# Half steps on three banks in grouped attention, a warmed TensorE, and re-ordered loads in a stack of cross-attention layers

### Which function is being tuned?

```python
# L0: 32 query heads of 8 features, 8 key heads (grouped); 256 rows and 256 keys; mask added
q = hidden_state @ Wq + bq; k = encoder @ Wk + bk; v = encoder @ Wv + bv
scores = jnp.einsum('bkgld,bksd->bkgls', q, k) * scale + mask
out = jnp.einsum('bkgls,bksd->bkgld', jax.nn.softmax(scores, axis=-1), v)
x = layernorm(out @ Wo + bo + hidden_state) * gamma + beta
# L1: two "wide" cross attentions (16 heads of 128 features, one learned key and value), then an MLP
x = x + cross_attention(layernorm(x), ctx, wq1, ...)
x = x + cross_attention(layernorm(x), ctx, wq2, ...)
x = x + gelu(layernorm(x) @ w_fc1 + b_fc1) @ w_fc2 + b_fc2
# L2: attention with one head of 256 features.  L3: 16 heads of 16, queries from x, keys from ctx and x, MLP
```

### Which lines change?

Grouped attention goes in 32 half steps of two score tiles, with three single banks for scores and three for transposes, where whole steps used two pairs; ScalarE copies one half step of four and VectorE three. The sums' reciprocals are transposed as a full 128x128 tile, zeroed ahead. The load of the square root's table moves behind the last copies. 32 matmuls on the zeroed tile run on TensorE before the first job. The mask and all later tiles are queued only once `first_a` and `first_b` have landed. The second wide layer's value rows are loaded and prepared in grouped attention (and the first's one step sooner), and the weights of the layers behind are loaded in the second wide layer and not in the first.

```diff
@@ -656,12 +656,15 @@
     name = "gqa"
     J, G, FD = 4, 4, 8
     STEPS = 4 * J
+    HALVES = 2 * STEPS
     BLOCKS = KC * NT
-    SM = 3
-    PTS = 3
+    RING = 3
+    SM = 6
+    PTS = 6
+    WARMING = 32
     k.push()
-    psS = k.ps(f"{name}_psS", [P, 2, 2 * BANK])
-    psT = k.ps(f"{name}_psT", [P, 2, BANK])
+    psS = k.ps(f"{name}_psS", [P, RING, BANK])
+    psT = k.ps(f"{name}_psT", [P, RING, BANK])
...
     Vpad = k.sb(f"{name}_Vpad", [P, NT, KC * G, J, 32])
-    Sm = k.sb(f"{name}_Sm", [P, SM, 2 * BANK])
-    PT = k.sb(f"{name}_PT", [P, PTS, 2, BANK])
-    nmax = k.sb(f"{name}_nmax", [P, SM, G])
+    Sm = k.sb(f"{name}_Sm", [P, SM, BANK])
+    PT = k.sb(f"{name}_PT", [P, PTS, BANK])
+    nmax = k.sb(f"{name}_nmax", [P, SM, 2])
     sums = k.sb(f"{name}_sums", [P, 2, G * J])
-    rec = k.sb(f"{name}_rec", [P, G * J])
-    recT = k.sb(f"{name}_recT", [G * J, P])
+    rec = k.sb(f"{name}_rec", [P, P])
+    recT = k.sb(f"{name}_recT", [P, P])
...
-    ZEROS = {"sel": 1, "first q": 2, "v": 3}
-
-
-    S2, S3 = psS[:, 1, 0:BANK], psS[:, 1, BANK:2 * BANK]
-    T0, T1, C0, C1 = psT[:, 0], psT[:, 1], psC[:, 0], psC[:, 1]
-    JOBS = [("k", 0, T0, "dve", -1), ("q", 0, T1, "dve", -1), ("ks", 0, C0, "act", -1), ("ks", 1, S2, "dve", -1),
-            ("qs", 0, C1, "act", -1), ("qs", 1, S3, "dve", -1), ("q", 1, T1, "dve", -1), ("v", 0, T0, "dve", -1),
-            ("ks", 2, C1, "act", 0), ("qs", 2, C1, "dve", 1), ("ks", 3, C1, "act", 2), ("qs", 3, C1, "dve", 3)]
+    ZEROS = {"sel": 1, "rec": 2, "first q": 3, "v": 4}
+
+
+    S2 = psS[:, 2]
+    T0, T1, T2, C0, C1 = psT[:, 0], psT[:, 1], psT[:, 2], psC[:, 0], psC[:, 1]
+    JOBS = [("k", 0, T0, "dve", -1), ("q", 0, T1, "dve", -1), ("ks", 0, C0, "act", -1), ("ks", 1, T2, "dve", -1),
+            ("qs", 0, C1, "act", -1), ("qs", 1, S2, "dve", -1), ("q", 1, T1, "dve", -1), ("v", 0, T0, "dve", -1),
+            ("ks", 2, C1, "act", 1), ("qs", 2, C1, "dve", 3), ("ks", 3, C1, "act", 5), ("qs", 3, C1, "dve", 7)]
...
-    def act_copies(n):
-        return n % 2 == 1
+    def copier(m):
+        return "act" if m % 4 == 2 else "dve"
+
+    def copies(m):
+
+        return copied[copier(m)], len([x for x in range(m + 1) if copier(x) == copier(m)])
...
 
-            def score(n):
-                c, qt, j = place(n)
-                if n == 1:
-                    for last in (named("ks", 1), named("qs", 1)):
-                        pe.wait_ge(*freed_by(last))
+            def score(m):
+                (c, qt, j), half = place(m // 2), m % 2
+                if m >= RING:
+                    pe.wait_ge(maxed, 2 * (m - RING + 1))
+                if m == 2:
+                    pe.wait_ge(*freed_by(named("qs", 1)))
                 if qt == 0:
+                    i = 2 * c + half
                     for kind in ("ks", "qs"):
-                        for i in (2 * c, 2 * c + 1):
-                            pe.wait_ge(*freed_by(named(kind, i)))
+                        pe.wait_ge(*freed_by(named(kind, i)))
                     if (c, j) != (0, 0):
-                        pe.wait_ge(padded, 2 * (j + J * c))
-                if n >= 2:
-                    pe.wait_ge(maxed, G * (n - 1))
-                for g in range(G):
-                    ins = nc.tensor.matmul(psS[:, n % 2, g * S:(g + 1) * S], Qz[:, j, G * c + g, qt * P:(qt + 1) * P],
-                                           Kst[:, G * c + g, :], start=True, stop=True)
-                    if g % 2 == 1:
-                        ins.then_inc(scored, 1)
-
-            def turn(n):
-                for half in range(2):
-                    if n == 0:
-                        last = [x for x in JOBS if x[2] is (T1 if half else T0)][-1]
-                        pe.wait_ge(*freed_by(last))
-                    else:
-                        pe.wait_ge(pt_second if half else pt_first, n)
-                    pe.wait_ge(exped, G * n + 2 * half + 2)
-                    for x in range(4):
-                        at = (4 * half + x) * P
-                        ins = nc.tensor.transpose(psT[:, half, x * P:(x + 1) * P], Sm[:, n % SM, at:at + P], ident)
-                    ins.then_inc(turned, 1)
+                        pe.wait_ge(padded, 2 * (j - 1 + J * c) + half + 1)
+                for x in range(2):
+                    g = G * c + 2 * half + x
+                    ins = nc.tensor.matmul(psS[:, m % RING, x * S:(x + 1) * S], Qz[:, j, g, qt * P:(qt + 1) * P],
+                                           Kst[:, g, :], start=True, stop=True)
+                ins.then_inc(scored, 1)
+
+            def turn(m):
+                if m < RING:
+                    last = [x for x in JOBS if x[2] is (T0, T1, T2)[m]][-1]
+                    pe.wait_ge(*freed_by(last))
+                else:
+                    pe.wait_ge(*copies(m - RING))
+                pe.wait_ge(exped, 2 * m + 2)
...
+            pe.wait_ge(zeroed, ZEROS["rec"])
+            for i in range(WARMING):
+                nc.tensor.matmul(psS[:, 0, 0:P], rec[:, :], rec[:, :], start=True, stop=True)
             for job in jobs_at(-1)[0:6]:
                 make(job)
             score(0)
+            score(1)
             for job in jobs_at(-1)[6:]:
                 make(job)
-            score(1)
-            for n in range(STEPS):
-                if n + 2 < STEPS:
-                    score(n + 2)
-                for job in jobs_at(n):
+            score(2)
+            for m in range(HALVES):
+                if m + RING < HALVES:
+                    score(m + RING)
+                for job in jobs_at(m):
                     make(job)
-                if n >= 2:
-                    context_of(n - 2)
-                u = n // J - 1
-                if n % J == 1 and u >= 0:
+                if m % 2 == 0 and m >= 4:
+                    context_of(m // 2 - 2)
+                u = m // (2 * J) - 1
+                turn(m)
+                if m % (2 * J) == 2 and u >= 0:
                     turn_rec(u)
-                if n % J == 2 and u >= 0:
+                if m % (2 * J) == 4 and u >= 0:
                     spread_rec(u)
-                turn(n)
...
-            for n in range(STEPS + 2):
-                if n < STEPS:
-                    exponentials(n)
-                if n == STEPS:
-
-                    nc.scalar.activation(unused[:, :], ident[:, 0:1], ACT.Sqrt)
-                if n >= 2 and act_copies(n - 2):
-                    copy_turned(n - 2)
-                for job in jobs_at(n - 1)[:max(n, 0)]:
+            for m in range(HALVES + 2):
+                if m < HALVES:
+                    exponentials(m)
+                if m >= 2 and copier(m - 2) == "act":
+                    copy_turned(m - 2)
+                for job in jobs_at(m - 1)[:max(m, 0)]:
                     take(job)
...
+            nc.scalar.activation(unused[:, :], ident[:, 0:1], ACT.Sqrt)
...
-            def top(n):
-                qt = n // J % 2
-                if n >= SM:
-                    dve.wait_ge(turned, 2 * (n - SM + 1))
-                for g in range(G):
-                    if g % 2 == 0:
-                        dve.wait_ge(scored, 2 * n + g // 2 + 1)
-                    at = slice(g * S, (g + 1) * S)
-                    nc.vector.tensor_tensor_reduce(Sm[:, n % SM, at], psS[:, n % 2, at], mask[:, qt, :], -1.0, 3.4e38,
-                                                   ALU.add, ALU.min, nmax[:, n % SM, g:g + 1]).then_inc(maxed, 1)
-
-            def copy_turned(n):
-                if n >= PTS:
-                    dve.wait_ge(pv_done, n - PTS + 1)
-                for half in range(1 if act_copies(n) else 0, 2):
-                    dve.wait_ge(turned, 2 * n + half + 1)
-                    nc.vector.tensor_copy(PT[:, n % PTS, half], psT[:, half]).then_inc(pt_second if half else pt_first, 1)
+            def top(m):
+                qt = m // (2 * J) % 2
+                if m >= SM:
+                    dve.wait_ge(turned, m - SM + 1)
+                dve.wait_ge(scored, m + 1)
+                for x in range(2):
+                    at = slice(x * S, (x + 1) * S)
+                    nc.vector.tensor_tensor_reduce(Sm[:, m % SM, at], psS[:, m % RING, at], mask[:, qt, :], -1.0, 3.4e38,
+                                                   ALU.add, ALU.min, nmax[:, m % SM, x:x + 1]).then_inc(maxed, 1)
+
+            def copy_turned(m):
+                dve.wait_ge(turned, m + 1)
+                if m >= PTS:
+                    dve.wait_ge(pv_done, (m - PTS) // 2 + 1)
+                nc.vector.tensor_copy(PT[:, m % PTS], psT[:, m % RING]).then_inc(copied["dve"], 1)
...
                     dve.wait_ge(rec_turned, u)
-                nc.vector.reciprocal(rec[:, :], sums[:, u % 2, :]).then_inc(rec_ready, 1)
+                nc.vector.reciprocal(rec[:, 0:G * J], sums[:, u % 2, :]).then_inc(rec_ready, 1)
...
             zero(sel[:, 0:2 * G, :].bitcast(F32))
+            zero(rec[:, :])
             zero(Qz[:, :, 0:G, :].bitcast(F32))
...
```

(149 more changed lines are left out.)

### What did one profiled run look like?

One profiled execution on the slowest core, in us unless ns is written; L12 is line 12 of the kernel. 1 busy time (PEld: TensorE's weight loads), 2 busy tenths in 40 slices (PEclk: granted clock), 3 DMA queues, 4 the chain that ended last, 5 costly groups with the idle time before them and its releaser, 6 DMA issues. The chain is left out here.

```text
span 347.4 us, 6319 instructions; the slowest of 8 cores (339.5 to 347.4 us)
## 1 busy us (share of the span) xinstructions
PE 292.8 (84%) x2212; PEld 255.5 (74%) x2212; DVE 199.1 (57%) x544; ACT 190.7 (55%) x516; POOL 132.2 (38%) x187
## 2 busy tenths in 40 slices
PE   0777888869899999779788999999979897988756
PEld 0665766538799999768487999999868665765445
DVE  0389889454787676663448776677540123679330
ACT  7389888523565665453545665556553232487252
POOL 7173970021746662596247256661500200100000
PEclk9999999977999999998999999999999969999969
DMA  7996050034699999627325555600300000600000
GB/s 182 325 272 193 21 164 1 2 66 147 185 286 329 325 280 309 241 93 221 112 66 179 182 164 171 215 30 2 121 0 2 0 0 0 245 0 2 2 0 15
DMA packets 10512, 44.72 MB, mean 129 GB/s; under 512 B 1137, under 2 KB 2161, under 8 KB 9202
## 3 DMA queue, kind: packets, MB, share of 16 engines
q1 hardware_dynamic: 7618, 29.91, 28.2%
q0 software_dynamic: 2448, 13.63, 12.1%
q10 hardware_dynamic: 416, 0.79, 1.0%
HBM read 44.19 MB, written 0.13 MB: 128 GB/s over the span
## 5 line engine op out<-in xcount | busy, mean ns | idle before, releaser
L1611 ACT ACTIVATE wide_psS<-wide_psS,wide_nmax 128x257 f32<-128x257 f32 x64 | 28.5, 445 | 53.1 <-DVE wide_nmax L1665 53.1
L1331 POOL TENSOR_TENSOR wide_qkv<-wide_qkv_full,wide_qkv 128x768 fp32r<-128x768 f32 x22 | 40.0, 1841 | 3.2 <-DMA wide_qkv<-in_qkv 3.0
L1436 POOL TENSOR_TENSOR wide_v<-wide_v_full,wide_v 128x512 fp32r<-128x512 f32 x16 | 20.5, 1284 | 52.6 <-ACT wide_v L1605 52.6
L931 ACT ACTIVATE gqa_Sm<-gqa_Sm,gqa_nmax 128x256 f32<-128x256 f32 x64 | 31.9, 502 | 3.9 <-DVE gqa_nmax L1047 3.8
L1523 PE MATMUL wide_psS<-wide_qk 128*128 128x258 f32 x192 | 30.8, 294 | 3.2 <-issue 2.7
L1556 PE MATMUL wide_psO<-wide_wo,wide_ctxT 128*128 128x256 f32 x128 | 31.5, 391 | 0.0
L1546 PE MATMUL wide_psC<-wide_PT,wide_v 128*128 128x256 f32 x192 | 31.3, 299 | 0.0
L1665 DVE TENSOR_REDUCE wide_nmax<-wide_psS 128x1 f32<-128x257 f32 x64 | 24.2, 419 | 10.7 <-PE wide_psS L1523 10.7
L1648 DVE SCALAR_TENSOR_TENSOR wide_qk<-wide_psQ,first_a,wide_qk 128x512 fp32r<-128x512 f32 x32 | 23.9, 746 | 10.5 <-ACT wide_qk L1598 10.5
L1523 PEld LDWEIGHTS wide_psS<-wide_qk 128*128 128x128 f32 x192 | 26.0, 189 | 4.5 <-issue 3.1
L1598 ACT ACTIVATE wide_qk<-wide_psQ,first_a 128x512 fp32r<-128x512 f32 x32 | 22.1, 689 | 12.2 <-PE wide_psQ L1486 11.8
(11 more groups left out here) (248 smaller groups left out, 695.1 us busy)
## 6 DMA issues: line engine op xcount, KB each, us to landing
wide_qkv_full<-in_qkv SPq DMA_DIRECT2D x16, 768.0 KB, 6.0
wide_qkv<-in_qkv POOLq DMA_DIRECT2D x11, 768.0 KB, 6.9
wide_wo<-in_wo SPq DMA_DIRECT2D x16, 256.0 KB, 5.6
wide_qkv_last<-in_qkv POOLq DMA_DIRECT2D x5, 768.0 KB, 7.6
value_rows<-in_bv SPq DMA_DIRECT2D x2, 1024.0 KB, 12.2
learned_value_rows<-in_bias_v SPq DMA_DIRECT2D x2, 1024.0 KB, 16.6
mlp_w<-in_w_fc SPq DMA_DIRECT2D x2, 1024.0 KB, 13.0
mlp_w<-in_mlp_w SPq DMA_DIRECT2D x2, 1024.0 KB, 8.2
```

The source lines that it names most:

```text
L931: nc.scalar.activation(Sm[:, n % SM, at], Sm[:, n % SM, at], ACT.Exp, bias=nmax[:, n % SM, g:g + 1], scale=-1.0, accum_out=place_of_sum).t ...
L1331: pool.tensor_tensor(self.qkv[g % self.QKV_RING][:, 1, piece], self.qkv_full[:, g % 2, piece], self.qkv[g % self.QKV_RING][:, 0, piece].bi ...
L1611: nc.scalar.activation(psS[:, n % RING, 0:KS], psS[:, n % RING, 0:KS], ACT.Exp, bias=nmax[:, n % 4:n % 4 + 1], accum_out=sums[:, h % 2, qt ...
```

### How fast was the old version?

| what | value |
|---|---|
| times of 3 runs | 351.29, 366.89, 349.25 us (median 351.29) |
| the profiled execution's own time | 349.36 us |
| its span, slowest core (core 2) | 347.4 us; cores 339.5 to 347.4 us |
| PE / DVE / ACT / POOL busy, whole span | 84% / 57% / 55% / 38% |
| `first_a` landed, first matmul | 8.79 us |
| first score matmul | 16.91 us |
| last exponential of grouped attention | about 62.1 us |
| end of grouped attention (last VectorE row of it) | about 73.0 us |
| first wide layer | 73.3 us to about 160 us |
| HBM traffic over the span | 128 GB/s on average |
| granted TensorE clock, mean of core 2 | 0.961 |

### Faster or slower?

Run time went down by 2.7%.

The kernel takes 341.57 us (median; 350.81 us before): a ratio of 0.9734, 95% interval 0.9685 to 0.9783, so 2.7% faster. The profiled executions took 341.24 us and 349.36 us.

A forecast was written before the change was run, and what follows sets the result against it. No engine loses work; idle time goes, with ScalarE's preparation the floor at the start. Gains of 2.5 + 3 + 1 + 2 = 8.5 us off the profiled 349.4 us give 341 us, taken as 342 us, range 337.5 to 347 us.

The forecast's parts named there:

- four terms: Gains of 2.5 us at the start, 3 and 1 us in grouped attention, 2 us in the first wide layer.
- the steps: Grouped attention, 17 to 62 us: three banks of half steps win back about 3 us of VectorE's idle time.
- the drain: End of grouped attention: freed of a table load between the last copies, it gives 1 us.
- under 7 us: VectorE's idle time from 17 to 62 us, of which half steps should win back about 3 us.
- Start: Before grouped attention: first tiles land about 2 us earlier, warmed projections run faster; 2.5 us gained.
- The projections run at the faster pace: Key and query projections, after warming: four matmuls at the 1.02 us pace, not 2.08 and 1.91 us.
- way to no gain: Slow warming matmuls outlast first_a's landing, and GpSimd's value rows hold the barrier ending grouped attention: near 350 us.
- First wide layer: TensorE's 2.0 us wait for GpSimd, itself waiting for a weight tile, vanishes with 6 MB of loads moved: 2 us.
- its queues have room: Second wide layer: its queues can take the later loads moved out of the first; no cost counted.

### Why the time came out as predicted, and two steps did not

The forecast was 342 us, and 341.57 us was measured. The main cause of the gain is the finer step of grouped attention: with the half steps alone, and loads and start as before, that stage took 49.0 us in place of 54.0 us on average, and the kernel 342.43 to 344.91 us, where the kernel before took 347.94 and 351.72 us in the same session. The next is GpSimd's 4.6 us subtraction of value rows, which left the first wide layer: with it and its load alone put back that layer takes 92.8 to 93.0 us on four cores and not 89.1 us. That the total came so close is in part luck: of the forecast's four terms none was within 0.5 us of what was measured, and a cost that it put at nothing was 2.1 us.

- **Grouped attention: forecast 3 us in the steps and 1 us in the drain, measured 2.4 and 2.7 us.** The mechanism in the steps was right, idle time of whole steps, and VectorE went from 84% to 100% busy between 35 and 45 us. The idle time of "under 7 us" from 17 to 62 us that the forecast drew on (6.6 us on core 2) has 2.0 us in it from before the first maximum, which the steps could not win back. The drain, from the last maximum to the next layer, was undersized, and for the wrong reason. The forecast credited the move of a table load there, which the trace before doesn't bear out (core 2, timeline):

```profile
62.90 1.28 ACT L985 ACT_TABLE_LOAD   x1
...
65.06 0.59 ACT L938 COPY gqa_PT<-gqa_psT 128x512 f32<-128x512 f32 x1 [0.67 <-PE gqa_psT L826]
```

  The load was done at 64.2 us, and the next copy still waited for TensorE until 65.06 us. This is read from the trace; no run moved the load by itself. Where the drain got shorter, rows of each kernel show, again on core 2: the last maximum, the first transposes that begin after it, the last multiplication with the values (context), and the first row of the wide layer. Before:

```profile
60.74 0.42 DVE L1047 CUSTOM_DVE_ANT_0 gqa_Sm<-gqa_psS,mask 128x256 f32<-128x256 f32 x1
...
62.78 1.09 PE L826 MATMUL gqa_psT<-consts,gqa_Sm 128*128 128x128 f32 x8 [1.21 <-ACT gqa_PT L938]
...
67.10 0.64 PE L844 MATMUL gqa_psC<-gqa_PT,gqa_Vpad 128*32 128x128 f32 x16
...
73.47 0.23 POOL L1444 TENSOR_TENSOR wide_key_full<-first_a 128x16 f32<-128x16 f32 x1
```

  and after:

```profile
57.70 0.42 DVE L1054 CUSTOM_DVE_ANT_0 gqa_Sm<-gqa_psS,mask 128x256 f32<-128x256 f32 x1
...
58.19 0.65 PE L829 MATMUL gqa_psT<-consts,gqa_Sm 128*128 128x128 f32 x4
...
61.37 0.64 PE L848 MATMUL gqa_psC<-gqa_PT,gqa_Vpad 128*32 128x128 f32 x16
...
67.74 0.22 POOL L1453 TENSOR_TENSOR wide_key_full<-first_a 128x16 f32<-128x16 f32 x1
```

  From the last maximum to the last context it was 6.4 us and is 3.7 us; from there on it is 6.4 us in both. So all of the gain lies in the transposes and copies, and none behind them, where the transposed reciprocals are used and, after the change, the table load stands. Before, 16 transposes (two whole steps) still had to start once the last maximum was begun, the first of them behind a copy of ScalarE; after, only 8 (two half steps). With two banks in place of three the drain stays at 10.0 us, so the third one isn't the cause. That third bank, which the forecast credited too, is worth 0.3 us in the whole stage.
- **Start: forecast 2.5 us, measured 0.7 us. This step failed.** "The projections run at the faster pace" held. What failed is that the forecast counted nothing for the length of the burst. The 32 warming matmuls ran from 1.88 us to 10.9 to 12.0 us by core, and the first projection began only behind them, on every core. The prediction had named a burst that outlasts the landing as part of its way to no gain; it came about, but alone did not undo the rest.

  Taken apart, in means of the cores: the first projection begins at 9.6 us before the change, at 7.8 us without warming, at 8.5 us with 20 warming matmuls and at 11.3 us with 32. From there to the first maximum it takes 10.3 us before, 9.9 us without warming and 8.0 us with 20 or 32. So the held-back loads (1.8 us sooner) and the warm TensorE (2.0 us less) gave more than the 2.5 us together, and the burst took 3.5 us back. The first query projection, forecast to end at 10 to 11 us, ended at 12.8 us on core 2, and at 10.4 us with 20. With 20 the first maximum comes at 16.4 us, without warming at 17.7 us, with 32 at 19.2 us: as applied, the warming is a loss of 1.5 us in the stage. Even the 0.7 us is not surely the new start's: with the half steps alone, and the start as before, the first maximum came at 19.3 us.

  The other part of the way to no gain did not come about: GpSimd's subtraction of the second layer's value rows ended at 62.0 to 66.3 us by core, and grouped attention at 67.7 to 68.9 us.

  The Trainium skill, in "TensorE: Matmul & The Clock Gate", section "What's actually happening", says that an idle TensorE starts at 1.2 GHz and that activity releases the throttle to 2.4 GHz. The durations here go that way: 634 ns for one matmul of the key projection without warming, 380 ns with it, and 2.04 us for four in place of 1.03 us. The granted clock of the profile reads 1.00 in both, so it does not show the lower level there.
- **First wide layer: forecast 2 us by a wait for a weight tile, measured 3.9 us, mostly by another wait.** The wait that the forecast named was the smaller part, and the term was undersized. That wait, 2.0 us, stood on the slowest core; the other cores had 0 to 1.4 us of it. The larger part, 2.4 to 2.7 us on each core, was a wait of TensorE for small copies of the learned key, which GpSimd made late because it had the value rows to subtract. On four of the eight cores the granted clock fell behind that wait (0.87 over the layer's last 13 us, 1.00 on all cores after the change). With the weights of the later layers alone put back the layer is only 0.4 us longer. The forecast took the value rows for bytes on a queue; they were first of all work on GpSimd.
- **Second wide layer: "its queues have room", forecast 0, measured 2.1 us lost. This step failed.** The queues were 49% to 65% busy from 185 to 225 us before, in stretches of 10 us on core 2, but the layer's weight tiles come one by one through the same queues: after the move GpSimd waited 3.8 us for one of them on the slowest core, and TensorE up to 2.8 us, 1.4 us in the mean of the cores. On that core the granted clock fell behind the wait too (0.86 and 0.80 from 215 to 225 us), and its layer took 92.7 us in place of 87.4 us. With the weights of the later layers put back into the first wide layer the second took 87.5 us and the kernel 337.74 to 338.56 us.

The sum, 8.5 us, came near 7.4 us (mean of the cores) and 8.1 us (slowest core), because the misses have both signs: start and second wide layer 3.9 us and the steps 0.6 us too hopeful, first wide layer and drain 3.6 us too timid.

### What carries over to other kernels?

Where three engines hand tiles round and each is 74% to 96% busy, try halving the step before adding buffers: here the finer step gave 4.8 us and the third bank 0.3 us, and half of the gain came at the end, where the pipeline drains. A warming burst stands ahead of the first real work on TensorE: cut it to end when the first tile lands. Before moving a load into a layer with idle queues, look at which tile there is waited for last; and look at what the idle engine computes with the data, since its lateness can be the real price.

### What did the runs show of the hardware that was not expected?

- The granted clock of the profile does not show the slow pace at the start: it reads 1.00 from 0 to 17 us before the change, where four matmuls took 2.08 us, and 1.00 where the same number took 1.02 us. Only the durations tell.
- A pause of 2.4 to 2.7 us had two prices. Before the change all cores had it near the end of the first wide layer, and the mean granted clock over the layer's last 13 us was then 0.87 on cores 1, 2, 3 and 7 and 1.00 on the others. Of the cores that had no wait for a weight tile there, two with the lower clock took 92.9 and 93.1 us, two with the full clock 91.2 us. Part of this difference is the clock at the layer's entry (next point); about 1 us of it is the lower clock behind the pause, by estimate from these rows and those of the next point.
- Both kernels pay for the clock at the entry of a wide layer, which the prediction did not look at. Behind TensorE's wait of 3.2 us there its granted clock was 0.50 from 72 to 77 us after the change (cores 0 and 7), the lower of its two levels, 1.2 and not 2.4 GHz. Over the first 20 us of the first wide layer it was 0.76 to 0.83 by core before and 0.75 to 0.83 after, and the one core with 0.83 after the change took 88.3 us for the layer, the others 88.9 to 89.2 us.
- GpSimd's subtraction of 128x2048 in float32 took 4.52 to 4.62 us. The Trainium skill, in "GPSIMD Engine Reference", section "3.1 Elementwise — side-by-side cycle accounting", gives 4497 ns for an addition of two such inputs, 2048 float32 each; this case's trace agrees within 3%.
- Before the change the first projection came at 8.05 to 11.71 us by core. With the mask and later tiles held back, and no warming, it came at 7.2 to 8.5 us; with the half steps alone, and the loads as before, at 7.8 to 11.3 us. So holding loads back also evens out the cores. Core 1, the last to start (first maximum at 21.9 us), gained 1.9 us with the change, where the mean shows 0.7 us.
